# Two attention-to-expert ramps reordered: three tiles' normalised rows ahead of the last routing pick, tables read in one go, the early tile table woven into the residual

**Profile.** How to read it: one execution, slowest core, us unless ns; L and a number is a source line. 1 busy time by engine, 2 the same in 40 slices (tenths; PEclk the granted TensorE clock), 3 DMA queues, 4 the chain that set the end, 5 groups by cost and what they waited for, 6 DMA issues and landing times.

```text
span 308.7 us, 8451 instructions
## 1 busy us (share of the span) xinstructions
PE 265.2 (86%) x2192; PEld 234.3 (76%) x2192; DVE 216.1 (70%) x1074; ACT 188.6 (61%) x602; POOL 181.3 (59%) x208
## 2 busy tenths in 40 slices
PE   7898699834999999999988897884499999999990
PEld 7666477523989999999975655553399999999990
DVE  3899878954497889888775697788648465665550
ACT  2777679640677879788807887762075656666640
POOL 6255888751777745555635358885177757455553
PEclk9999989995699999999999999997569999999997
DMA  7996110146778998998129001115767798998700
GB/s 200 342 408 274 35 45 31 50 157 173 197 207 243 284 266 245 273 257 240 37 53 245 0 17 44 50 49 167 209 174 212 227 288 244 277 262 257 228 24 0
DMA packets 39966, 53.97 MB, mean 175 GB/s; under 512 B 5707, under 2 KB 26321, under 8 KB 39664
## 3 DMA queue, kind: packets, MB, share of 16 engines
q1 hardware_dynamic: 35088, 43.94, 49.4%
q0 software_dynamic: 4544, 9.09, 8.2%
q10 hardware_dynamic: 288, 0.40, 0.5%
HBM read 43.00 MB, written 11.36 MB: 176 GB/s over the span
## 4 chain that ended last, share of the span: by engine, by line
PE 55%; DVE 13%; POOL 11%; issue 10%; DMA 3%; ACT 3%; POOLq 1%; SPq 1%; DVEq 0%; ACTq 0%
PE bank L1212 22%; PE pO L1223 21%; POOL sorted_rows L379 8%; PE bank L1200 3%; PE bank L1039 2%; DVE ROW L792 2%; POOL ROW L368 2%; DMA sorted_rows<-ROW,slot 2%; DMA rows<-sorted_rows 2%; DVE bnB L684 2%; PE pO L1150 2%; PE pO L1039 1%; ACT xn L480 1%; POOL rA L327 1%; PE pO L1095 1%
## 5 line engine op out<-in xcount | busy, mean ns | idle before, releaser
L558 ACT ACTIVATE hT<-bank,stage 128x128 f32<-128x128 f32 x312 | 88.3, 366 | 29.3 <-PE bank L1212 27.8
L1212 PE MATMUL bank<-rT,stage 128*128 128x128 f32 x624 | 88.8, 288 | 0.0
L1223 PE MATMUL pO<-W,hT 128*128 x624 | 83.1, 278 | 0.0
L1212 PEld LDWEIGHTS bank<-rT,stage 128*128 128x128 f32 x624 | 80.7, 202 | 0.8 <-DVE rT L927 0.4
L1223 PEld LDWEIGHTS pO<-W,hT 128*128 128x128 f32 x624 | 76.9, 195 | 0.3 <-issue 0.3
L379 POOL DMA_INDIRECT sorted_rows<-ROW,slot x64 | 63.3, 989 | 20.5 <-issue 19.9
L413 POOL DMA_INDIRECT out_dram<-ob,rows x39 | 37.9, 972 | 27.0 <-DVE ob L946 18.3
L413 POOL DMA_INDIRECT x_rows<-ob,rows x39 | 37.9, 971 | 26.5 <-DVE ob L955 17.4
L911 DVE TENSOR_SCALAR hat<-rows 128x128 f32<-128x128 f32 x78 | 27.6, 354 | 25.4 <-DMA rows<-sorted_rows 24.2
L368 POOL TENSOR_TENSOR ROW<-pinB,minus_half 128x8 f32<-128x8 f32 (+1 forms) x16 | 21.8, 1360 | 30.4 <-DVE pinB L730 30.3
L1200 PE MATMUL bank<-ident,hat 128*128 128x128 f32 x78 | 23.0, 295 | 13.4 <-DVE hat L911 13.0
(11 more groups left out here) (180 smaller groups left out, 421.1 us busy)
## 6 DMA issues: line engine op xcount, KB each, us to landing
stage<-in_EX_dram SPq DMA_DIRECT2D x78, 323.0 KB
rows<-sorted_rows SPq DMA_DIRECT2D x78, 72.0 KB, 3.2
W<-in_W_dram SPq DMA_DIRECT2D x2, 2048.0 KB, 13.6
X<-x_rows SPq DMA_DIRECT2D x8, 276.0 KB, 5.1
X<-in_x_dram SPq DMA_DIRECT2D x8, 256.0 KB, 6.4
ctxT<-in_ctxT_dram SPq DMA_DIRECT2D x8, 256.0 KB, 6.6
sorted_rows<-pad_rows SPq DMA_DIRECT2D x18, 72.0 KB
sorted_rows<-ROW,slot POOLq DMA_INDIRECT x64, 2.4
```

The lines of the kernel that those rows point to most:

```text
L558: ins = act.activation(hT[s % 3][:, part], pH[s % 3][:, part], func, bias=stage[s % NS][:, F + c:F + c + 1])
L1212: ins = pe.matmul(pH[s % 3][:, part], stage[s % NS][:, part], rT[s % 3][:, :], start=True, stop=True)
L1223: ins = pe.matmul(pO[:, s % 2, 0:D], hT[s % 3][:, c * P:(c + 1) * P], W2[l][:, bass.ds(experts[l][s] * F + c * P, P)], start=c == 0, stop= ...
```

**Old kernel.**

- median of 3 runs: 310.01 us (309.21 to 311.75)
- profiled execution: 310.53 us, its span 308.7 us
- busy share: PE 86%, PEld 76%, DVE 70%, ACT 61%, POOL 59%
- chain that ended last: PE 55%, DVE 13%, POOL 11%, issue 10%, DMA 3%, ACT 3%
- scatter to `sorted_rows` (POOL): 64 issues, 989 ns each
- `pow_b` (POOL): 16, 1360 ns each on average
- `make_hat` (DVE): 78, 354 ns each, idle before them 25.4 us, released by the row loads
- first and second product (PE): 624 matmuls of 288 ns and 624 of 278 ns, 8 of each per tile

**Task.**

```python
x = x + tanh(g_xattn[0]) * attention_0(layernorm(x), ctx)   # 64 sequences of 64 tokens, D = 128
x = x + tanh(g_ffn[0])   * moe_0(layernorm(x))              # argmax of 8 centroids, ReLU 128 -> 512 -> 128, sigmoid gate
x = x + tanh(g_xattn[1]) * attention_1(layernorm(x), ctx)
x = x + tanh(g_ffn[1])   * moe_1(layernorm(x))              # argmax of 8, GELU 128 -> 512 -> 128, softmax score
```

**Modification.**

- Both ramps: SP reads the experts of 8 tiles and the blocks of 13 from the early table with one multiple load each, loads four stages ahead of the rows instead of three, and then issues one stage after every second row load instead of after each.
- Both ramps: `route_pick` of the last group runs after the third tile's `make_hat` instead of the second's. Its ranks on PE, `route_slot` and columns move one step later. In layer 1 the scoring of that group moves from step 1 to step 4, and ACT's columns from ahead of the tiles to after the third.
- Layer 0: the last attention step issues five scatters, not three, ahead of `pow_b` of group 6; the columns of group 6 move from the last attention step into the ramp, on DVE ahead of `route_pick` and on ACT after the first tile's activation.
- POOL: `pow_b` of group 7 comes after the scatters of 8 tiles in layer 0 and of 4 tiles in layer 1. Before, it came first.
- PE: one or two matmuls without a use of their result (`warm_up`) at the end of attention; `prep_value(1)` moves there.
- DVE: the early table's eleven small operations are woven between and behind the residual's four row operations. Layer 0's statistics of groups 6 and 7 get steps of their own, shifts go ahead of statistics, and `value_bias` goes ahead of the statistics of group 1.

```diff
-    STATS = (((3, 4), (5,), (6, 7)), ((2, 3, 4), (5, 6), (7,)))
-    SCATTERS = (((3, 0),) * 6, ((0, 2), (2, 1), (3, 1), (3, 1), (3, 1), (3, 0)))
+    STATS = (((3, 4), (5,), (), (6,), (7,)), ((2, 3, 4), (5, 6), (7,)))
+    NS, NR, NO, NF = 8, 16, 8, 4
+    SCATTERS = (((3, 0),) * 5 + ((5, 0),), ((0, 2), (2, 1), (3, 1), (3, 1), (3, 1), (3, 0)))
...
-                def load_stage(s):
-                    expert = load_table(sp, eid, s, 1, E - 1)[0]
...
                     wait_table(s)
-                    block = load_table(sp, blk, s, 1, DUMMY)[0]
...
-                for s in range(3):
-                    load_stage(s)
+                wait_table(0)
+                experts = load_table(sp, eid, 0, NS, E - 1)
+                for s in range(NF):
+                    load_stage(s, experts)
+                blocks = load_table(sp, blk, 0, CHUNK, DUMMY)
                 for s in range(CHUNK):
-                    load_rows(s)
-                    if s + 3 < NS:
-                        load_stage(s + 3)
+                    load_rows(s, blocks)
+                    if s % 2 and NF + s // 2 < NS:
+                        load_stage(NF + s // 2, experts)
...
-                scatter_rows(l, gone, max(early, (NB - 3) * GT))
+                middle = max(early, (NB - (1, 2)[l]) * GT)
+                scatter_rows(l, gone, middle)
                 pow_b(l, NB - 1)
-                scatter_rows(l, max(early, (NB - 3) * GT), TILES)
+                scatter_rows(l, middle, TILES)
...
-                    if b is not None:
+                    if b is not None and (l, b) != (0, NB - 2):
                         columns(l, b)
...
-                if l == 1:
-                    columns(1, NB - 1)
...
-                    if (l, s) == (0, 3):
-                        columns(0, NB - 1)
+                    if (l, s) == (0, 0):
+                        columns(0, NB - 2)
+                    if s == 3 - l:
+                        columns(l, NB - 1)
...
-            def residual(l, i):
+            def residual(l, i, table):
...
-                link(dve.reciprocal(two, pO4[:, :, :, VW - 1]))
+                recip = mark(dve.reciprocal(two, pO4[:, :, :, VW - 1]))
...
-                for j in range(GT):
-                    ins = dve.scalar_tensor_tensor(ROW[:, tt, 0:D + E], pO4[:, j // 2, j % 2, 0:D + E], rden[:, tt:tt + 1],
-                                                   X[:, tt, 0:D + E], ALU.mult, ALU.add)
-                ins.then_inc(s_x1, 1)
-
-            def early_table(l):
-
-                dve.wait_ge(s_full, l + 1)
...
+                    return dve.scalar_tensor_tensor(ROW[:, tt, 0:D + E], pO4[:, j // 2, j % 2, 0:D + E], rden[:, tt:tt + 1],
+                                                    X[:, tt, 0:D + E], ALU.mult, ALU.add)
+                if table:
+                    dve.wait_ge(s_full, l + 1)
+                    made = mark(dve.tensor_scalar(full_i[:, :], fcnt_i[:, :], 7, None, ALU.logical_shift_right))
+                after(recip)
+                row(0)
+                if table:
+                    after(made)
+                    made = mark(dve.tensor_copy(full[:, :], full_i[:, :]))
+                row(1)
+                if table:
+                    after(made)
+                    ends = mark(dve.tensor_tensor_scan(fend[:, :], ones[0:1, 0:E], full[:, :], 0.0, ALU.mult, ALU.add))
+                    made = mark(dve.tensor_scalar(fskip[:, :], full[:, :], -1.0, float(REGION), ALU.mult, ALU.add))
+                row(2)
+                if table:
+                    after(ends)
+                    ends = mark(dve.tensor_tensor(fpast[:, :, :], iota_s[0:1, 0:CHUNK].unsqueeze(2).to_broadcast(te),
+                                                  fend[:, :].unsqueeze(1).to_broadcast(te), ALU.is_ge))
+                row(3).then_inc(s_x1, 1)
+                if table:
+                    after(made)
+                    after(ends)
+                    made = mark(dve.tensor_tensor(fjump[:, :, :], fpast[:, :, :], fskip[:, :].unsqueeze(1).to_broadcast(te),
+                                                  ALU.mult))
+                    ends = mark(dve.reduce_sum(eid_f[:, 0:CHUNK], fpast[:, :, :], X_AXIS))
+                    after(made)
+                    made = mark(dve.reduce_sum(blk_f[:, 0:CHUNK], fjump[:, :, :], X_AXIS))
+                    after(ends)
+                    dve.tensor_scalar(eid[:, 0:CHUNK], eid_f[:, 0:CHUNK], float(E - 1), None, ALU.min)
+                    dve.tensor_scalar(taken_end[:, 1:E + 1], fend[:, :], float(CHUNK), None, ALU.min).then_inc(s_taken, 1)
+                    after(made)
+                    dve.tensor_tensor(blk[:, 0:CHUNK], blk_f[:, 0:CHUNK], iota_s[0:1, 0:CHUNK], ALU.add).then_inc(s_eid, 1)

...
                 shift_a(0, 0)
+                value_bias()
                 stats_a(0, 1)
-                value_bias()
                 shift_a(0, 1)
...
-                        if b == EARLY + 1:
-                            early_table(l)
                         if b == EARLY + 2:
                             early_taken(l)
+                    if l == 0 and 0 < i < G - 2:
+                        shift_a(0, i + 2)
                     for g in stats_in_step(l, i):
                         if (l, g) != (0, 3):
                             stats_a(l, g)
-                    if i + 2 < G and (l, i) != (0, 0):
-                        shift_a(l, i + 2)
+                    if l == 1 and i + 2 < G:
+                        shift_a(1, i + 2)
                     if (l, i) == (0, 1):
                         gate_scale()
-                    if b is not None:
+                    if b is not None and (l, b) != (0, NB - 2):
                         route_columns(l, b)
-                    residual(l, i)
+                    residual(l, i, b == EARLY + 1)
...
-                    if i == -3:
+                    if i == -2:
+                        if l == 0:
+                            route_columns(0, NB - 2)
                         route_pick(l, NB - 1, NB - 2 if l == 1 else None)
-                    if i == -1:
+                    if i == 0:
                         route_slot(l, NB - 1)
                         if l == 1:
                             route_columns(1, NB - 1)
-                    if i == 0 and l == 0:
-                        route_columns(0, NB - 1)
                     if i == 1:
+                        if l == 0:
+                            route_columns(0, NB - 1)
                         later_counts(l)
-                        if l == 1:
-                            route_score(1, NB - 1)
+                    if i == 4 and l == 1:
+                        route_score(1, NB - 1)
                     if i == 2:
                         later_table(l)
...
+            def warm_up(count):
+
+                for k in range(count):
+                    pe.matmul(pK[:, :], ident[:, :], ctxT[:, 0:W], start=True, stop=True)
...
                     prep_gate(1)
+                    warm_up(1)
+                    prep_value(1)
+                    warm_up(1)
+                else:
+                    warm_up(1)
...
-                    if i == -1:
-                        if l == 0:
-                            prep_value(1)
+                    if i == 0:
                         ranks(l, NB - 1)
```

More of the change, by code:

```diff
@@ L49, in build @@
     EARLY = 4
-    STATS = (((3, 4), (5,), (6, 7)), ((2, 3, 4), (5, 6), (7,)))
-    NS, NR, NO = 8, 16, 8
-    SCATTERS = (((3, 0),) * 6, ((0, 2), (2, 1), (3, 1), (3, 1), (3, 1), (3, 0)))
+    STATS = (((3, 4), (5,), (), (6,), (7,)), ((2, 3, 4), (5, 6), (7,)))
+    NS, NR, NO, NF = 8, 16, 8, 4
+    SCATTERS = (((3, 0),) * 5 + ((5, 0),), ((0, 2), (2, 1), (3, 1), (3, 1), (3, 1), (3, 0)))
     CHUNK = 13
@@ L253, in wait_table, with load_stage @@
                     sp.wait_ge(s_eid, 2 * l + (1 if s < CHUNK else 2))
-                def load_stage(s):
+                def load_stage(s, known=None):
                     wait_table(s)
-                    expert = load_table(sp, eid, s, 1, E - 1)[0]
+                    expert = load_table(sp, eid, s, 1, E - 1)[0] if known is None else known[s]
                     if l == 1 or s >= NS:
@@ L261, in load_stage, with load_rows @@
                                  ).then_inc(s_stage[s % NS], 16)
-                def load_rows(s):
+                def load_rows(s, known=None):
                     wait_table(s)
-                    block = load_table(sp, blk, s, 1, DUMMY)[0]
+                    block = load_table(sp, blk, s, 1, DUMMY)[0] if known is None else known[s]
                     if s == 0:
@@ L786, in residual, with row @@
                 two = rden[:, part].rearrange("p (b j) -> p b j", b=2)
-                link(dve.reciprocal(two, pO4[:, :, :, VW - 1]))
+                recip = mark(dve.reciprocal(two, pO4[:, :, :, VW - 1]))
                 if (l, i) == (0, 0):
                     dve.wait_ge(s_xz, 1)
-                for j in range(GT):
```

(4 more changed lines are left out.)

**Outcome.** The edit cost 0.86% of the run time.

The changed kernel took 313.42 us (median of four runs, 311.91 to 314.77), the kernel before 310.64 us beside it. The ratio is 1.0086 with a 95% interval of 1.0044 to 1.0128: slower by 0.9%. The profiled execution took 311.91 us, its span is 310.1 us (308.7 before). Ratios here leave out executions more than 1.5% above the fastest of the same kernel (3 of 10 with `pow_b` first, 4 of 10 with the columns ahead, 2 of 4 and 1 of 4 in the last two experiments, 1 of 20 of the kernel before beside the first four), so a ratio can differ from that of the medians in microseconds, which are of all executions.

A forecast was written before the change was run, and what follows sets the result against it. It took PE standing still in both ramps, waiting for early scatters and row loads, as the loss to cut. 310.0 - 4.5 (layer 0) - 3 (layer 1) + 0.5 (attention) = 303.0 us, range 299.0 to 307.0.

The forecast's parts named there:

- net 4.5 us: Layer 0's ramp: estimated net gain of 4.5 us after the delayed pow_b takes back 2 to 3 us.
- 3 for the issue: Layer 0's ramp: five scatters ahead of group 6's pow_b let the last early scatter issue about 3 us earlier.
- 2 for the rows: Layer 0's second tile: row loads following each other without table reads save about 2 us more.
- 2 to 3 for `pow_b`: Layer 0, last group: pow_b behind eight scatters begins near 77 us, DVE waits at step 1; takes back 2 to 3 us.
- the dummy matmuls: PE ahead of layer 0's expert phase: they may keep the clock up; no size given.
- the losing side: Both layers: DVE and ACT block on the delayed pow_b, each layer gives its gain back; 311 us.
- Layer 1's ramp: Layer 1: first rows at about the same time, less row wait at second and third tile, pick moved; gain 3 us.
- The attention steps: Attention changes little: woven table saves issue gaps, one more pow on POOL costs about 1 us where POOL paces; +0.5 in sum.

The follow-up runs named there:

- the last two experiments: The changed kernel with layer 0's columns and both layers' pad-fill counts made sooner (308.79 us, 0.983); the same plus layer 1's last score at step 1 (307.1 us, 0.9835).
- the first four: Single edits to the changed kernel: pow_b ahead of late scatters (1.0077), group 6's columns ahead (0.9984), last score at step 1 (1.0049), early table in one piece (1.0115).
- the last kernel: The changed kernel with layer 0's columns and both layers' pad-fill counts made sooner, layer 1's last score at step 1: 307.1 us, ratio 0.9835 to before.

**Why the prediction was wrong.**

It forecast 303.0 us, faster by 2.3%, with a range of 299.0 to 307.0. The kernel took 313.42 us, slower by 0.9% than before.

**The main cause.** The ramps did become faster, but in each layer a wait behind the ramp took the lead back. All marks here are counted from the scores of the last attention group, group 7. In layer 0 it was the delayed `pow_b` of that group: the third tile's second product came 2.1 us sooner than before (24.8 instead of 26.9), then DVE waited 3.53 us for `pow_b`, PE 2.73 us behind DVE, and the fourth tile's came 2.0 us later (30.8 instead of 28.8). The layer ended 2.1 us later (97.5 instead of 95.4). In layer 1 it was the 14th tile: the first 13 expert tiles come from an early table, and the row load of the 14th waits for the late scatters on POOL and the fills of the pads on SP. The lead stood at 2.8 us at the tenth tile and at 0.6 at the 14th, since DVE waited 3.85 us for the 14th tile's rows, 2.15 before.

The 14th tile stood behind `pow_b` in layer 0 as well. With `pow_b` back ahead of all late scatters DVE no longer waited for it, but PE took 4.9 us more than its steady pace around the 14th tile, and the kernel took 313.83 us (1.0077). With the late columns and the counts for the pad fills made sooner, the last score of layer 1 at its old step, and everything else of the change kept, the 14th load came at 33.4 us in layer 0 and 33.5 in layer 1 (40.1 and 36.6 in the changed kernel), no time was lost there, and the kernel took 307.1 us against 311.2 before: a ratio of 0.9835 (0.9762 to 0.9907), or 0.987 by the medians. The kernel before lost only about 1.2 us around the 14th tiles of both layers together, so by this estimate most of that gain is the change's own; no run put these edits into the kernel before.

**The sum.** The prediction gave layer 0 a net 4.5 us, but its stated terms, 3 for the issue and 2 for the rows less 2 to 3 for `pow_b`, add up to 2 to 3; the rest could only be the dummy matmuls, which had no price. It named the losing side itself, DVE blocked on the delayed `pow_b` and a time of 311 us, and gave 0.10 to a time within 1%.

**The early scatters' issue was right, their landing was not.** The prediction took an issue of the last early scatter about 3 us sooner as rows about 3 us sooner. The issue moved from 67.05 to 63.88 us, but the landing took 6.09 us instead of 2.27, so that the first row load went out at 70.19 instead of 69.54 us. The woven table is ready later, and the four loads of expert weights (stage loads, 323 KB each), issued from 62.40 us on, ran beside the last scatters. With the table back in one piece they went out at 61.08 us and the landing took at most 3.8 us, but the kernel took 313.85 us, no less. The Trainium skill, in "DMA: Bandwidth & Descriptors", section "Anatomy of one DMA", gives a DMA issued from GpSimd a fixed cost of about 2.0 us, and a time for its bytes on top. The 2.27 us of the kernel before agrees with that; the 6.09 us beside stage loads does not, and the measurement decides.

**Rows in sequence paid, 1.4 of the forecast 2 us.** The second tile's normalised rows came 0.69 us after the first's (72.13 and 72.82 us), against 2.06 us before (71.41 and 73.47).

**The delayed pow_b was mis-sized, by a wait that the sum had not seen.** This is the step that failed in layer 0. The prediction let it begin near 77 us behind eight scatters, and priced DVE's wait at 2 to 3 us. It began at 83.68 us, since POOL stood still for 7.30 us in front of the fifth of these scatters: group 6's columns were now made by ACT behind the first tile's activation. Behind DVE's wait of 3.53 us the granted clock fell to 1.2 GHz again, and the fourth tile came 4.1 us later than the steady flow had it. With only those columns moved ahead of the tiles, `pow_b` began 6.3 us sooner after the scores, DVE did not wait for it, and layer 0 ended at 95.7 us instead of 97.5. The ratio was 0.9984 instead of 1.0086; the medians show half of that gain (311.97 us, 1.004). In another execution of the same layer 0 DVE's wait was 1.25 us, and the layer ended at 96.7 us, so the size of this loss varies.

**Layer 1's ramp gave its 3 us, and the 14th tile took them.** This is the step that failed in layer 1: the wait behind the ramp was put at nothing. The lead of 2.8 us at the tenth tile is about the 3 us forecast. But the last score, moved to step 4, held POOL for 5.93 us in front of the last four scatters, and with them the 14th load. With the score alone back at step 1 the layer ended 87.4 us after its scores instead of 90.2 (90.8 before), and the kernel took 311.77 us (1.0049, an interval that overlaps the changed kernel's). The 0.6 us that layer 1 kept is within what executions differ by: two others of the same layer 1 ended it at 90.8 and 91.6 us.

**The dummy matmuls came too late to keep the clock.** In layer 0 it fell at 63.0 us, just behind 2.76 us in which PE stood idle ahead of group 7's probabilities, and the dummies ran at 1.2 GHz (one of them in 2.05 us). In the kernel before it fell later, at 68.7 us, in the idle time ahead of the first tile. The full rate returned sooner: PEclk was 0.83 at 76 to 78 us, against 0.50 there before and 0.90 at 82 to 84. The third tile's eight first products took 1.14 us instead of 1.91. No run left the dummies out, so what they did for this is not shown.

**The attention steps** were about as forecast. From the first scores of layer 0 to group 7's it took 47.95 us, 47.12 before, 47.4 with the columns ahead, and 48.2 to 48.4 in four other kernels (51.1 in one, whose second group came 3 us late); no run isolated this.

What stays open: with pow_b ahead of all late scatters one row load took 5.41 us to land, and layer 0 ended later (99.3 us) than its 14th load at 38.8 us would give by the other runs. Its row loads from 88 to 120 us took a median of 5.1 us to land, against 3.3 before and 3.9 in the changed kernel; why is open. The split of the last kernel's gain between sooner columns and sooner counts is open too.

**What to carry to other kernels.**

When the start of a pipeline is made faster, look for the next load that waits for work on an engine off the path, and ask when that work ends after the change. Here 13 tiles of buffered work hid a load that had almost no slack before: DVE already waited for the 14th tile's rows, 0.39 us in layer 0 and 2.15 us in layer 1. Price a moved operation by what stands in front of it and what that waits for: eight scatters were counted here, but not the columns that the fifth one needed. Follow each moved operation to everyone who waits for it, also the slow scatter engine, before a gain is counted.

**What the runs showed of the hardware.**

- An indirect scatter's landing went from 2.27 to 6.09 us when four loads of 323 KB ran beside it, at 331 and 358 GB/s from 65 to 67 us; with these loads issued 1.3 us sooner it took at most 3.8 us.
- A row load of 72 KB issued from 88 to 120 us, in layer 0's steady flow, took between 2.8 and 5.9 us to land in four kernels (medians 3.3, 3.9, 4.1 and 5.1), with DMA engines busy for 77 to 98% of the time from 96 to 112 us.
